# Value products of a head issued together, with the values as the weight, in four 32-column strips of TensorE

## The chip, the cores and the metric

The kernel runs on one core of one Trainium2 chip. The metric is the device time of one execution in microseconds. Before the change three runs gave a median of 1435.72 us (1429.53 to 1436.44). One more execution was profiled; it took 1441.45 us.

## The reference

One layer of a vision tower for 4 images of 512 tokens of width 256: a gated projection of the tokens, a class token put in front, differential attention, and a mixture of 64 experts. The change touches attention alone:

```python
h = concat([cls_tok, tok(x)], axis=1)                 # 4 x 513 x 256
x = layernorm(h)
# 16 heads; q1, q2, k1, k2 have 16 columns a head, v has 32
a1 = softmax(causal(q1 @ k1.T * scale)); a2 = softmax(causal(q2 @ k2.T * scale))
att = a1 - lam_full[head] * a2
y = att @ v                                            # 513 x 32 for each head
y = (y - mean(y)) / sqrt(var(y) + 1e-5) * (1 - LAMBDA_INIT)
h = h + y.reshape(4, 513, 512) @ Wc
h = h + experts(layernorm(h))                          # second stage
```

## The kernel before

The program has two stages, one after the other. The first makes the tokens and the attention and writes `h` and the attention's output to DRAM; the second routes the rows to the experts. The first stage starts with a prologue for image 0 (weights turned, tokens, q, k, v) and then runs one loop over *slots*. A slot is one query tile of 128 tokens of one head: `NQ` = 4 tiles a head, 16 heads and 4 images make `B * SLOTS` = 256 slots. The 513th query of an image (the tail) is computed apart. Query tile i sees i + 1 key tiles, so a head has 10 pairs of a query tile and a key tile.

Each engine's program is written out by hand and walks over the same slots, with fixed lags in slots: `L_ATT` = 5, `L_TURN` = 7, `L_TAKE` = 8, `L_PV` = 9, `L_Y` = 10. For tile c:

- TensorE, slot c: `scores` (L955, L957), both softmaxes' products and the causal mask, into PSUM banks 0 to 3. It waits until the exponentials of two slots before are done.
- VectorE, slot c: the negated row maximum (L761). ScalarE, slot c: two exponentials with row sums (L535).
- VectorE, slot c + 5: both softmaxes combined into `pr` (L770), with `coefs` for the head at its first tile (L686, L688).
- TensorE, slot c + 7: `turn`, i + 1 transposes of the combined tile (L967) into bank 5 (even tiles) or 7 (odd ones).
- slot c + 8: the turned tile copied to `att_t` in SBUF, even tiles by VectorE (L779), odd ones by ScalarE (L526).
- TensorE, slot c + 9: `values` (L982). The turned weights `att_t`, 128 columns, are TensorE's stationary operand, the 32 columns of `v` of the head are moved; i + 1 products are summed in columns 32 i to 32 i + 31 of bank `YB` = 4.
- VectorE, slot c + 10 of the last tile: `take_y` (L696) scales the head's four results out of PSUM into `yraw`. Every four heads, `centre`, `spread` and `scale_y` normalise them, with GpSimd for the squares and the power.

An f32 matmul is two passes in the trace, each a load of the stationary operand (PEld) and a matmul (PE); a transpose, and the products of q and k, are one.

Pieces of other work are hosted in the slots (`hosted`, `piece`): the next image's tokens, norms, q, k and v, this image's tail, and the output projection (`yt`, `pc`) of the image before, which may start at `PROJECT` = `L_Y` + 4. The last image hosts no work for a next one. In the last piece of q, k and v, and in some others, a weight narrower than the array occurs: L877 with one column is the value row of the 513th token.

```python
for sl in range(END):                                  # TensorE, L1004
    if sl < B * SLOTS: scores(sl)
    if sl in piece_at: run(*piece_at[sl], PIECE_BANK[sl % NQ])
    if 0 <= sl - L_TURN < B * SLOTS: turn(sl - L_TURN)
    if 0 <= sl - L_PV < B * SLOTS: values(sl - L_PV)
```

## Time and profile before

| | before |
|---|---|
| median of 3 runs (lowest, highest) | 1435.72 us (1429.53, 1436.44) |
| profiled execution, its own time | 1441.45 us |
| its span on the core | 1439.7 us |
| busy: TensorE matmuls, weight loads | 1139.8 us (79%), 888.8 us (62%) |
| busy: VectorE, ScalarE, GpSimd | 880.3 us (61%), 688.6 us (48%), 423.2 us (29%) |
| TensorE's granted clock, mean | 0.83 of full speed |

The span runs from the first instruction to the last. Matmuls are pipelined and their ends are modelled, so the busy time of a group of matmuls reaches into the next group; what a group keeps the engine from is read from its start to the next start. The granted clock is a share of 2.4 GHz; it has two levels, 1.0 and 0.5 (1.2 GHz), and a mean lies between them. The loop over the heads fills the span from about 100 to 822 us; the second stage begins at 846 us.

### The profile page before, as it was taken

Reading aid. Unit: us, or ns where it says so; the run is one execution under the profiler, and the core shown is the slowest. Engines: PE = TensorE matmul, PEld = TensorE weight load, DVE = VectorE, ACT = ScalarE, POOL = GpSimd, SP = SyncE. Lnnn points to the kernel's source line nnn. Section 1 sums busy time; section 2 is a strip of 40 time slices with the busy share of each in tenths; the row PEclk is TensorE's granted clock in tenths of the full one; section 3 lists DMA queues with packets and bytes.
Section 4 is the critical chain, followed back from the end, with each engine's and each line's share of the span. In section 5 each row is a group of like instructions: output and inputs, shape, how many; then the busy total and the mean of one; then the engine's idle time right before and its main releaser. Section 6 shows DMA issues by size and latency. Waiting matters only on the chain. (4 is left out here: it accounts for less than half of the span.)

```text
span 1439.7 us, 22486 instructions
## 1 busy us (share of the span) xinstructions
PE 1139.8 (79%) x6152; PEld 888.8 (62%) x6152; DVE 880.3 (61%) x2471; ACT 688.6 (48%) x2007; POOL 423.2 (29%) x436
## 2 busy tenths in 40 slices
PE   6889999999999999998999847542414999877780
PEld 5558765888667877667768735322303777766670
DVE  3336886767867768678668638887201444455666
ACT  2145456545555544546545312432312777666670
POOL 1000120011201101111011111777761667655561
PEclk8798789989899998888866565876756999989995
DMA  9194336723367233472211057222229555666555
GB/s 229 62 323 134 108 107 235 231 71 129 95 211 234 76 102 125 134 257 62 65 45 45 0 157 241 105 105 109 108 82 294 153 173 178 189 212 191 186 157 188
DMA packets 158828, 212.76 MB, mean 148 GB/s; under 512 B 33658, under 2 KB 113153, under 8 KB 156686
## 3 DMA queue, kind: packets, MB, share of 16 engines
q1 hardware_dynamic: 140810, 174.87, 38.9%
q0 software_dynamic: 15616, 34.72, 6.6%
q10 hardware_dynamic: 2312, 2.10, 0.4%
q8 instruction: 40, 0.66, 0.2%
q14 instruction: 50, 0.41, 0.1%
HBM read 110.34 MB, written 109.62 MB: 153 GB/s over the span
## 5 line engine op out<-in xcount | busy, mean ns | idle before, releaser
L535 ACT ACTIVATE pr<-ps,negm 128x128 f32<-128x128 f32 (+3 forms) x512 | 265.2, 524 | 296.7 <-DVE negm L761 295.9
L761 DVE TENSOR_REDUCE negm<-ps 128x2 f32<-128x256 f32 (+3 forms) x256 | 210.0, 820 | 100.1 <-PE ps L957 98.4
L1256 POOL DMA_INDIRECT y_rows<-x2t x192 | 189.8, 989 | 145.0 <-ACT x2t L1330 76.4
L982 PEld LDWEIGHTS ps<-v,att_t 128*128 128x128 f32 x1280 | 199.2, 228 | 7.6 <-issue 6.3
L420 POOL TENSOR_TENSOR ysq<-y 128x512 f32<-128x512 f32 (+1 forms) x20 | 20.8, 1038 | 619.7 <-DVE y L714 619.7
L955 PE MATMUL ps<-k,q 128*128 128x128 f32 (+3 forms) x512 | 197.0, 443 | 6.6 <-ACT pr L535 3.9
L982 PE MATMUL ps<-v,att_t 128*128 128x32 f32 x1280 | 195.7, 289 | 0.9 <-DVE yraw L696 0.9
L1249 POOL DMA_INDIRECT x_pages<-wres,slot x136 | 132.3, 973 | 66.2 <-issue 36.2
L1321 ACT COPY hsh<-wres 128x512 f32 x192 | 118.8, 619 | 63.3 <-issue 56.6
L967 PE MATMUL ps<-ident,pr 128*128 128x128 f32 x640 | 136.2, 319 | 9.3 <-DVE att_t L779 9.3
L770 DVE SCALAR_TENSOR_TENSOR pr<-pr,coef 128x128 f32<-128x128 f32 (+3 forms) x256 | 141.7, 555 | 2.3
L1737 PE MATMUL ps<-hsh,hid 128*128 128x256 f32 x384 | 129.1, 419 | 15.2 <-DVE hid L1583 10.6
L1724 PE MATMUL ps<-ident,x2t 128*128 128x128 f32 x384 | 83.6, 302 | 72.0 <-DMA x2t<-x_pages 72.0
L1724 PEld LDWEIGHTS ps<-ident,x2t 128*128 128x128 f32 x384 | 71.8, 200 | 98.4 <-issue 55.8
L1578 DVE COPY x2t<-ps 128x256 f32<-128x256 f32 x192 | 80.7, 421 | 81.0 <-PE ps L1724 79.1
L957 PE MATMUL ps<-causal,identb 128*128 128x128 bf16 x512 | 127.0, 253 | 0.0
L1731 PE MATMUL ps<-x2t,hsh 128*128 128x128 f32 x768 | 124.0, 286 | 0.2 <-DVE x2t L1578 0.2
L1583 DVE TENSOR_TENSOR hid<-x2t 128x128 f32<-128x128 f32 x192 | 56.2, 293 | 109.1 <-ACT x2t L1326 102.8
L955 PEld LDWEIGHTS ps<-k,q 128*128 128x128 f32 x512 | 116.4, 229 | 9.5 <-ACT pr L535 6.1
L967 PEld LDWEIGHTS ps<-ident,pr 128*128 128x128 f32 x640 | 91.0, 168 | 45.0 <-issue 24.7
L1731 PEld LDWEIGHTS ps<-x2t,hsh 128*128 128x128 f32 x768 | 109.5, 205 | 0.7 <-DVE x2t L1578 0.6
L535 ACT ACTIVATION_READ_ACCUMULATOR pr<-ps,negm 128x1 f32 x512 | 101.3, 198 | 0.0
(265 smaller groups left out, 1789.5 us busy)
## 6 DMA issues: line engine op xcount, KB each, us to landing
x_pages<-empty_row SPq DMA_DIRECT2D x48, 544.0 KB, 4.3
x2t<-x_pages SPq DMA_DIRECT2D x192, 128.5 KB
head_scratch<-qs SPq DMA_DIRECT2D x32, 512.0 KB, 3.9
head_scratch<-ks SPq DMA_DIRECT2D x32, 512.0 KB, 4.0
q<-head_scratch SPq DMA_DIRECT2D x128, 128.0 KB, 2.8
k<-head_scratch SPq DMA_DIRECT2D x64, 256.0 KB, 3.2
xraw<-in_x_dram SPq DMA_DIRECT2D x4, 2048.0 KB, 10.5
wres<-in_L_ffn_up_w_dram SPq DMA_DIRECT2D x8, 1024.0 KB, 12.3
```

The source lines that it names most:

```text
L535: e = nc.scalar.activation(pr[:, n % 2, m, po[i]:po[i] + nk], score_view(i)[:, m, :], ACT.Exp, bias=negm[:, n % 2, i, m:m + 1], accum_out= ...
L761: nc.vector.tensor_reduce(negm[:, n % 2, i, :], score_view(i), AX_X, ALU.max, negate=True).then_inc(max_sb, 1)
L770: nc.vector.scalar_tensor_tensor(out=pr[:, n % 2, 0, cut], in0=pr[:, n % 2, 1, cut], scalar=coef[:, n % 2, i:i + 1], in1=pr[:, n % 2, 0, cut],
L955: nc.tensor.matmul(dst[:, m, :], q4[:, n % QB, m, P * i:P * (i + 1)], k4[:, n % QB, 0:nk], start=True, stop=False)
L957: last = nc.tensor.matmul(dst[:, m, P * i:nk], identb[:, :], causal[:, :], start=False, stop=True)
L967: last = nc.tensor.transpose(ps[:, TP[c % 2], P * j:P * (j + 1)], pr[:, n % 2, 0, po[i] + P * j:po[i] + P * (j + 1)], ident[:, :])
L982: last = nc.tensor.matmul(ps[:, YB, VD * i:VD * (i + 1)], att_t[:, po[i] + P * j:po[i] + P * (j + 1)], v[:, b % 2, j, VD * n:VD * (n + 1)] ...
L1249: nc.gpsimd.indirect_dma_start(xs[:, :], bass.IndirectOffsetOnAxis(slot[0:m, t, j:j + 1].bitcast(U32), 0), xc[0:m, k, j, :], None).then_in ...
L1256: nc.gpsimd.indirect_dma_start(ys[:, :], bass.IndirectOffsetOnAxis(xg[:, u, IDW:IDW + 1].bitcast(U32), 0), y[:, i % WB, :], None, bounds_c ...
L1724: last = nc.tensor.transpose(ps[:, u % 2, P * c:P * (c + 1)], xg[:, u, c:D:DC], ident[:, :])
L1731: last = nc.tensor.matmul(ps[:, 2 + u % 2, 0:P], wst[:, u % WB, I * c:I * (c + 1)], xgt[:, u % 2, c, :], start=(c == 0), stop=(c == DC - 1))
L1737: nc.tensor.matmul(ps[:, 4 + u % 2, 0:D], hid[:, u % 2, :], wst[:, u % WB, DC * I:WC], start=True, stop=True).then_inc(down_ps, 1)
```

## The change

All ten products of a head are now issued in one group, after the head's last tile has been taken. The operands are exchanged: the 32 columns of `v` are the stationary operand and the 128 columns of the turned weights are moved. The result of query tile i, turned (32 x 128), lands on PSUM partitions 32 i to 32 i + 31, so the four query tiles lie in four strips of 32 columns of TensorE's array, and one bank of 128 x 128 holds a head. The order is by key tile, then query tile: strips 0, 1, 2, 3, 1, 2, 3, 2, 3, 3. ScalarE copies that bank to `yt_raw`, TensorE transposes it once (`back`) into the bank's next 128 columns, and `take_y` reads those.

`values` of head n stands in slot 4 n + 12, as its last tile did; the copy in slot 4 n + 13, behind the exponentials; `back` in slot 4 n + 14; `take_y` in slot 4 n + 15, two later than before, and `L_Y` with it. `att_t` gets a second place for a head's first tile. To make room, `first_row` and `cls_row` move into a tile shared with `tm`, on partition 32, and are set by VectorE; some semaphores are merged.

```diff
-        att_t = sb("att_t", [P, po[NQ]])
+        att_t = sb("att_t", [P, po[NQ] + P])
+        yt_raw = sb("yt_raw", [P, P])
...
-        tm = sb("tm", [H, H * VD])
+        tail_mix = sb("tail_mix", [VD + 1, H * VD])
+        tm = tail_mix[0:H, :]
+        cls_row = tail_mix[VD:VD + 1, 0:D]
+        first_row = tail_mix[VD:VD + 1, D:D + P]
...
-        L_ATT, L_TURN, L_TAKE, L_PV, L_Y = NQ + 1, NQ + 3, NQ + 4, NQ + 5, NQ + 6
+        L_ATT, L_TURN, L_TAKE = NQ + 1, NQ + 3, NQ + 4
+        L_PV, L_YTR, L_BACK, L_Y = L_TAKE + 1, L_TAKE + 2, L_TAKE + 3, L_TAKE + 4
...
+        def att_tile(n, i):
+
+            if i == 0 and n % 2:
+                return att_t[:, po[NQ]:po[NQ] + P]
+            return att_t[:, po[i]:po[i + 1]]
+
+        def head_due(sl, lag):
+
+            c = sl - lag
+            return c // NQ if 0 <= c < B * SLOTS and c % NQ == NQ - 1 else None
...
+            def turn_y(n):
+
+                act.wait_ge(pv_ps, n + 1)
+                wait(act, yb_ps, n)
+                nc.scalar.copy(yt_raw[:, :], ps[:, YB, 0:P]).then_inc(ytr_sb, 1)
...
-                    i = c % NQ
+                    n, i = divmod(c, NQ)
                     act.wait_ge(att_ps, c + 1)
-                    wait(act, pv_ps, c - NQ + 1)
-                    nc.scalar.copy(att_t[:, po[i]:po[i + 1]], ps[:, TP[1], 0:P * (i + 1)]).then_inc(attt_odd, 1)
+                    wait(act, pv_ps, n)
+                    nc.scalar.copy(att_tile(n, i), ps[:, TP[1], 0:P * (i + 1)]).then_inc(attt_odd, 1)
...
             nc.vector.memset(mv[:, :, :], 1.0).then_inc(dve_const, 1)
+            nc.vector.memset(first_row[:, 0:1], 1.0).then_inc(dve_const, 1)
+            nc.vector.memset(first_row[:, 1:P], 0.0).then_inc(dve_const, 1)
...
-                dve.wait_ge(pv_ps, NQ * (n + 1))
+                dve.wait_ge(yb_ps, n + 1)
                 nc.vector.tensor_tensor(yraw[:, NQ * (n % HG):NQ * (n % HG + 1), :],
-                                        ps[:, YB, 0:NQ * VD].rearrange("p (i d) -> p i d", d=VD),
+                                        ps[:, YB, P:P + NQ * VD].rearrange("p (i d) -> p i d", d=VD),
...
-                    wait(dve, pv_ps, c - NQ + 1)
-                    nc.vector.tensor_copy(att_t[:, po[i]:po[i + 1]], ps[:, TP[0], 0:P * (i + 1)]
+                    wait(dve, pv_ps, n - 1 if i == 0 else n)
+                    nc.vector.tensor_copy(att_tile(n, i), ps[:, TP[0], 0:P * (i + 1)]
...
-            def values(c):
-
-                (b, n), i = divmod(c // NQ, H), c % NQ
-                pe.wait_ge(attt_even if c % 2 == 0 else attt_odd, c // 2 + 1)
-                if n == 0:
-
-                    pe.wait_ge(v_sb, b * NR + (i + 1))
-                if i == 0:
-
-                    wait(pe, y_sb, c // NQ)
-                for j in range(i + 1):
-                    last = nc.tensor.matmul(ps[:, YB, VD * i:VD * (i + 1)], att_t[:, po[i] + P * j:po[i] + P * (j + 1)],
-                                            v[:, b % 2, j, VD * n:VD * (n + 1)], start=(j == 0), stop=(j == i))
+            def values(n):
+
+                b, hd = divmod(n, H)
+                pe.wait_ge(attt_even, NQ // 2 * (n + 1))
+                pe.wait_ge(attt_odd, NQ // 2 * (n + 1))
+                if hd == 0:
+
+                    pe.wait_ge(v_sb, b * NR + NQ)
+
+                wait(pe, y_sb, n)
+                for j in range(NQ):
+                    for i in range(j, NQ):
+                        last = nc.tensor.matmul(ps[VD * i:VD * (i + 1), YB, 0:P],
+                                                v[:, b % 2, j, VD * hd:VD * (hd + 1)],
+                                                att_tile(n, i)[:, P * j:P * (j + 1)], start=(j == 0), stop=(j == i))
                 last.then_inc(pv_ps, 1)
+
+            def back(n):
+
+                pe.wait_ge(ytr_sb, n + 1)
+                nc.tensor.transpose(ps[:, YB, P:2 * P], yt_raw[:, :], ident[:, :]).then_inc(yb_ps, 1)
...
-                if 0 <= sl - L_PV < B * SLOTS:
-                    values(sl - L_PV)
+                if head_due(sl, L_PV) is not None:
+                    values(head_due(sl, L_PV))
+                if head_due(sl, L_BACK) is not None:
+                    back(head_due(sl, L_BACK))
```

How it moves instructions is seen best in slots that host little. On TensorE before, from the end of a slot with a first tile on: `pr` is the combined tile that is turned, `v,att_t` the value products, `k,q` and `causal` the scores, `xt_tok` a hosted piece.

```order
L967 MATMUL ps<-ident,pr 128x128 x2
L982 MATMUL ps<-v,att_t 128x32 x4
L955 MATMUL ps<-k,q 128x256
L957 MATMUL ps<-causal,identb 128x128
L955 MATMUL ps<-k,q 128x256
L957 MATMUL ps<-causal,identb 128x128
L832 MATMUL ps<-xt_tok,w0t 128x256 x2
L832 MATMUL ps<-xt_tok,w1t 128x256 x2
L967 MATMUL ps<-ident,pr 128x128 x3
L982 MATMUL ps<-v,att_t 128x32
```

The same place of the changed kernel, on TensorE, behind the two transposes, in a head that hosts nothing there, up to the transpose back:

```order
L1003 MATMUL ps<-att_t,v 32x128 x10
L975 MATMUL ps<-k,q 128x256
L977 MATMUL ps<-causal,identb 128x128
L975 MATMUL ps<-k,q 128x256
L977 MATMUL ps<-causal,identb 128x128
L987 MATMUL ps<-ident,pr 128x128 x3
L975 MATMUL ps<-k,q 128x384
L977 MATMUL ps<-causal,identb 128x128
L975 MATMUL ps<-k,q 128x384
L977 MATMUL ps<-causal,identb 128x128
L987 MATMUL ps<-ident,pr 128x128 x4
L1011 MATMUL ps<-ident,yt_raw 128x128
```

The four products of the last tile have become ten, the single product behind the three transposes is gone, and one transpose stands behind the four.

On ScalarE before, the slots of a second and a third tile; `negm` is the negated maximum, `ks` and `v` belong to hosted pieces:

```order
L526 COPY att_t<-ps 128x256
L535 ACTIVATE pr,lsum<-ps,negm 128x256 x2
L470 ACTIVATE ks<-ps 128x512
L535 ACTIVATE pr,lsum<-ps,negm 128x384 x2
L486 COPY v<-ps 128x512
```

And of the changed kernel:

```order
L543 COPY att_t<-ps 128x256
L552 ACTIVATE pr,lsum<-ps,negm 128x256 x2
L532 COPY yt_raw<-ps 128x128
L481 ACTIVATE ks<-ps 128x512
L552 ACTIVATE pr,lsum<-ps,negm 128x384 x2
```

The copy to `yt_raw` stands behind the second tile's exponentials and ahead of that slot's hosted piece.

## Rows read from the trace of the kernel before

**Rows 1.** Busy time by stretch: PE, PEld, DVE, ACT, POOL, granted clock, DMA.

```profile
104.00:822.00 718.00, 680.21 (x3908) 534.09 (x3908) 522.59 (x1185) 379.45 (x1266) 79.59 (x44) 0.86 0.39 126
410.00:435.00 25.00, 24.60 (x130) 15.43 (x129) 16.42 (x35) 15.16 (x47) 0.00 (x0) 1.00 0.56 198
374.00:384.00 10.00, 7.69 (x60) 6.39 (x60) 9.82 (x23) 5.59 (x21) 2.51 (x2) 1.00 0.52 154
790.00:806.00 16.00, 15.79 (x74) 13.71 (x73) 13.88 (x34) 8.52 (x34) 3.94 (x2) 0.52 0.00 1
```

**Rows 2.** The same by 4 us, VectorE busy over 3.8.

```profile
160.00:164.00 4.00, 4.00 (x30) 3.54 (x29) 3.91 (x8) 1.77 (x4) 2.39 (x1) 1.00 0.29 82
...
796.00:800.00 4.00, 3.98 (x20) 3.51 (x20) 3.93 (x8) 2.78 (x8) 2.37 (x2) 0.50 0.00 0
```

**Rows 3.** Groups, 104 to 822 us: count, busy us, mean ns, idle before.

```profile
L982 PE MATMUL ps<-v,att_t 128*128 128x32 f32 x1279 | 195.4, 289 | 0.9 <-DVE yraw L696 0.9
...
L526 ACT COPY att_t<-ps 128x256 f32<-128x256 f32 x64 | 24.2, 379 | 5.0 <-PE ps L967 4.9
```

**Rows 4.** Timeline of TensorE at 2.4 GHz: start us, length us, what.

```profile
601.25 0.31 PE L982 MATMUL ps<-v,att_t 128*128 128x32 f32 x2
601.39 0.42 PE L955 MATMUL ps<-k,q 128*128 128x384 f32 x1
...
601.95 0.23 PE L957 MATMUL ps<-causal,identb 128*128 128x128 bf16 x1
602.02 1.94 PE L877 MATMUL ps<-wv,xt 128*128 128x512 f32 x4
603.79 0.60 PE L967 MATMUL ps<-ident,pr 128*128 128x128 f32 x4
604.23 0.53 PE L982 MATMUL ps<-v,att_t 128*128 128x32 f32 x4
604.60 0.47 PE L955 MATMUL ps<-k,q 128*128 128x512 f32 x1
...
605.27 0.23 PE L957 MATMUL ps<-causal,identb 128*128 128x128 bf16 x1
605.43 1.88 PE L877 MATMUL ps<-wv,xt 128*1 128x512 f32 x4
607.24 0.33 PE L967 MATMUL ps<-ident,pr 128*128 128x128 f32 x1
...
610.38 0.98 PE L982 MATMUL ps<-v,att_t 128*128 128x32 f32 x8
611.20 0.36 PE L955 MATMUL ps<-k,q 128*128 128x256 f32 x1
```

**Rows 5.** Timeline of TensorE at 1.2 GHz.

```profile
799.56 1.75 PE L982 MATMUL ps<-v,att_t 128*128 128x32 f32 x8
801.13 0.56 PE L955 MATMUL ps<-k,q 128*128 128x256 f32 x1
```

**Rows 6.** Timeline of the weight loads, one column wide.

```profile
605.43 0.09 PEld L877 LDWEIGHTS ps<-wv,xt 128*1 128x1 f32 x2
605.86 0.08 PEld L877 LDWEIGHTS ps<-wv,xt 128*1 128x1 f32 x1 [0.35 <-issue]
```

**Rows 7.** Timeline of a slot with a second tile, maximum to transposes.

```profile
611.92 0.69 DVE L761 TENSOR_REDUCE negm<-ps 128x2 f32<-128x512 f32 x1
...
613.47 0.20 ACT L535 ACTIVATION_READ_ACCUMULATOR pr<-ps,negm 128x1 f32 x1
...
614.65 0.60 PE L967 MATMUL ps<-ident,pr 128*128 128x128 f32 x4
```

**Rows 8.** Timeline of the loop's end.

```profile
818.52 3.89 PE L982 MATMUL ps<-v,att_t 128*128 128x32 f32 x18
...
818.76 0.59 ACT L526 COPY att_t<-ps 128x512 f32<-128x512 f32 x1 [3.16 <-PE ps L967]
```

**Rows 9.** Timeline of VectorE in the prologue, idle time before and what ended it.

```profile
7.28 0.69 DVE L556 TENSOR_TENSOR pr<-pr 128x512 f32<-128x512 f32 x1 [2.26 <-DMA cls_row<-in_cls_tok_dram]
```

More of the change, by code:

```diff
@@ L281, in left @@
                     "v": (v_sb, t * NR + (i + 1)), "tt": (tt_sb, t + 1), "tv": (tm_sb, t + 1), "ty": (ty_sb, t + 1),
-                    "so": (so_sb, t + 1), "ts": (texp_sb, 3 * t + 1), "yt": (yt_sb, t * NR + (i + 1)), "pc": (pc_sb, t * NR + (i + 1))}[kind]
+                    "so": (so_sb, t + 1), "ts": (texp_sb, 4 * t + 1), "yt": (yt_sb, t * NR + (i + 1)), "pc": (pc_sb, t * NR + (i + 1))}[kind]
         block = ctx.enter_context(nc.Block())
@@ L348, in _ @@
                 splits[1] += 1
-            sp.wait_ge(empty_sb, 2)
+            sp.wait_ge(pool_const, 13)
             for sl in range(B * SLOTS):
@@ L402, in _ @@
             nc.gpsimd.tensor_copy(identb[:, :], ident[:, :]).then_inc(pool_const, 1)
-            nc.gpsimd.memset(first_row[0:1, 0:1], 1.0).then_inc(pool_const, 1)
-            nc.gpsimd.memset(empty_row[:, :], 0.0).then_inc(empty_sb, 1)
-            pool.wait_ge(empty_sb, 1)
+            nc.gpsimd.memset(empty_row[:, :], 0.0).then_inc(pool_const, 1)
+            pool.wait_ge(pool_const, 12)
             nc.gpsimd.iota(empty_row[:, D:D + 1].bitcast(I32), [[0, 1]], base=YR, channel_multiplier=0
-                           ).then_inc(empty_sb, 1)
+                           ).then_inc(pool_const, 1)
             def norm_scale(t):
@@ L433, in _ @@
         def _(act):
-            act.wait_ge(dve_const, 6)
+            act.wait_ge(dve_const, 8)
             nc.scalar.activation(lam_s[:, :, :], lam_s[:, :, :], ACT.Exp).then_inc(lam_exp, 1)
@@ L482, in piece @@
                     act.wait_ge(v_ps, t * NR + (i + 1))
-                    wait(act, pv_ps, (t - 1) * SLOTS)
+                    wait(act, pv_ps, (t - 1) * H)
                     wait(act, tv_ps, t - 1)
@@ L508, in tail_exp @@
                 nc.scalar.activation(pt[:, S:T], self_s[:, :], ACT.Exp, bias=negt[:, 0:1]).then_inc(texp_sb, 1)
-                act.wait_ge(texp_sb, 3 * b + 2)
+                act.wait_ge(texp_sb, 4 * b + 2)
                 nc.scalar.activation(lt[:, 0:1], pt[:, S:T], ACT.Identity, bias=lt[:, 1:2]).then_inc(texp_sb, 1)
-                act.wait_ge(texp_sb, 3 * b + 3)
+                act.wait_ge(texp_sb, 4 * b + 3)
                 wait(act, tt_ps, b)
                 nc.scalar.copy(pt2[:, :], pt[2 * HS:3 * HS, :])
-                nc.scalar.copy(lt2[:, :], lt[2 * HS:3 * HS, 0:1]).then_inc(tcopy_sb, 1)
+                nc.scalar.copy(lt2[:, :], lt[2 * HS:3 * HS, 0:1]).then_inc(texp_sb, 1)
+            def turn_y(n):
+                act.wait_ge(pv_ps, n + 1)
+                wait(act, yb_ps, n)
+                nc.scalar.copy(yt_raw[:, :], ps[:, YB, 0:P]).then_inc(ytr_sb, 1)
             for k, (kind, i, t) in enumerate(prologue):
@@ L538, in _ @@
                     e.then_inc(exp_sb, 1)
+                if head_due(sl, L_YTR) is not None:
+                    turn_y(head_due(sl, L_YTR))
                 if sl in piece_at:
@@ L634, in piece @@
                     dve.wait_ge(ts_ps, 2 * t + 1)
-                    wait(dve, texp_sb, 3 * t)
+                    wait(dve, texp_sb, 4 * t)
                     nc.vector.tensor_copy(self_s[:, :], src[0:TC, 0:1]).then_inc(so_sb, 1)
@@ L754, in _ @@
             for sl in range(END):
-                c = sl - L_Y
-                if 0 <= c < B * SLOTS and c % NQ == NQ - 1:
-                    take_y(c // NQ)
+                if head_due(sl, L_Y) is not None:
+                    take_y(head_due(sl, L_Y))
                 if sl < B * SLOTS:
@@ L795, in _ @@
         def _(pe):
-            pe.wait_ge(pool_const, 13)
+            pe.wait_ge(pool_const, 11)
             for n, (raw, _) in enumerate(wt_jobs):
@@ L806, in _ @@
             pe.wait_ge(wt_odd, len(wt_jobs) // 2)
-            pe.wait_ge(dve_const, 6)
+            pe.wait_ge(dve_const, 8)
             pe.wait_ge(consts_in, 5 * 16)
@@ L842, in piece @@
                     if i == 0:
-                        last = nc.tensor.matmul(dst[0:m, 0:D], first_row[0:1, 0:m], cls_row[0:1, :], start=False,
+                        last = nc.tensor.matmul(dst[0:m, 0:D], first_row[:, 0:m], cls_row, start=False,
                                                 stop=True)
@@ L915, in piece @@
                     take_waits(dst)
-                    nc.tensor.matmul(dst[0:1, :], ones[0:H, :], tm[:, :], start=True, stop=True).then_inc(ty_ps, 1)
+                    nc.tensor.matmul(dst[0:1, :], ones[0:H, :], tm, start=True, stop=True).then_inc(ty_ps, 1)
                 elif kind == "yt":
```

26 lines of the change are left out of this document (11 added, 15 removed).

## The prediction

> **What bounds the kernel now.** I read the busy times by stretch first. From 104 to 822 us, the loop over the 64 heads, TensorE is busy for 680.21 of 718 us and VectorE for 522.59 [rows 1]. Inside it there are three regimes. From 410 to 435 us TensorE is full (24.60 of 25) at a granted clock of 1.00, which is 2.4 GHz, with VectorE at two thirds. From 374 to 384 us VectorE is full (9.82 of 10) and TensorE is not (7.69). From 790 to 806 us the clock is 0.52, so nearly all of it at the lower level of 1.2 GHz, and TensorE is full again (15.79 of 16). VectorE is over 95% busy in 38 of the 180 pieces of 4 us of the loop [rows 2] (the first and the last of them); TensorE is often full in these too. I therefore let four fifths of any TensorE time saved or added reach the end. It is an estimate, between 0.95 (680.21/718) and what remains if every one of the 38 were VectorE's alone (0.79).
>
> The mean clock of 0.86 means that 0.28 of the loop, 201 us, runs at 1.2 GHz. That stretches the value products: their passes are busy for 195.4 us [rows 3]. At 2.4 GHz the four groups of a head show 0.31 + 0.53 + 0.75 + 0.98 = 2.57 us in the same measure (0.75 for the group of six, between 0.53 and 0.98 in equal steps) [rows 4], 164.5 us for 64 heads. The stretch is 195.4/164.5 = 1.19, and I use it for what is added too.
>
> **What goes.** A value product is two passes, each a load of 128 columns of weight and a matmul of 32 columns. What a group takes from TensorE's time is the distance from its start to the next start [rows 4]: 0.14 for two passes (601.25 to 601.39), 0.37 for four, 0.82 for eight; by the same step of 0.11 per pass, 0.59 for six. One head: 1.92 us. At 1.2 GHz a group of eight takes 1.57 (799.56 to 801.13) [rows 5], about double.
>
> **What comes.** (a) Twenty passes per head with 32 columns of weight and 128 columns moving. The trace has no such pass, but its two sides. A 128-column f32 stream takes 0.11 us: four transposes last 0.44 (603.79 to 604.23). A narrow weight with 512 columns moving is no faster than a wide one: 605.43 to 607.24 is 1.81 for four passes, against 1.77 for the wide ones at 602.02 [rows 4]. So a pass costs 0.109, set by its columns, and all the question is how many run at once. No row shows two column strips side by side. Ends: none at once, 20 x 0.109 = 2.18; all four strips free of each other, the fourth strip's eight passes, 0.87. Between them lies what an engine gives that starts matmuls in their written order and lets only different strips overlap. The two passes of a product share a strip and follow each other, the next product starts beside the second pass, and so each product adds one pass length: ten, one more for the first, one more where strip 3 follows itself, 12 x 0.109 = 1.31. I take this: the rows show starts in order only.
>
> (b) Going into narrow tiles and out of them. From the mask product to a wide product is 0.07 us (601.95 to 602.02), to a narrow one 0.16 (605.27 to 605.43), so 0.09 more; on leaving, 1.81 less four passes of 0.43 leaves 0.09 [rows 4] (0.43 is how far apart two passes load there, 605.43 and 605.86 [rows 6]). Per head 0.18; nothing of it is free.
>
> (c) One more transpose per head, 0.11. Together 1.31 + 0.18 + 0.11 = 1.60, so 0.32 us less per head; for 64 heads, stretched by 1.19, 24 us of TensorE; four fifths of that is 19.5.
>
> (d) A copy per head on ScalarE. The nearest rows are a copy of 128x256, 379 ns, and nothing; ScalarE is busy 379.45 of 718 [rows 1, 3], so 64 x 0.38 = 24 us fit. The danger is not its length but that the transpose back waits for it, with the scores of the next slot queued behind on TensorE. The copy stands behind the exponentials of the slot's second tile. In a slot of that kind the scores end near 611.9, the maximum starts at 611.92, the second exponential's sum is read out until 613.67, and TensorE leaves its four transposes at 614.65 + 0.44 = 615.09 [rows 7]; the copy would be ready at about 614.1. The cover is a hosted product between, of 1.77 us like the one at 602.02. Without it, and with the 0.14 of values gone, TensorE would come at 613.2 and wait about 0.9 us; but the scores behind wait for the same exponentials anyway, so only copy and transpose, 0.5, are new. By the plan, 14 heads host nothing in both of these slots, 11 of them in the last batch: 7 us. I count half, 3 us, since TensorE's own path is twice as long there while it runs at 1.2 GHz. Bounds 0 and 64 x 0.5 = 32.
>
> (e) At the loop's end, the last 18 passes run at 1.2 GHz from 818.52 for 3.89 us, while ScalarE's last copy ends at 819.35 [rows 8]. In their place, all ten products start behind that copy, 0.83 later, and stand 12 x 0.22 + 0.36 + 0.38 (copy) + 0.22, 4.43 with the 0.83, and two hand-overs of some 0.2: 1 us more, on the path.
>
> (f) Nothing: take_y two slots later (the sums it scales by are kept for three heads), the projection pieces one slot later, and two memsets on VectorE, which there waits 2.26 us for a DMA [rows 9]. The doubled first tile of the transposed weights lets VectorE's copy for the next head go on; ScalarE's next copy now waits for all ten products, but the exponential behind it needs scores that TensorE issues after them, so it delays nothing that could start. SP's and GpSimd's queues are not passed by any of this.
>
> Sum: -19.5 + 3 + 1 = -15.5 us against the profiled execution's own 1441.45 (span 1439.7 and 1.75 around it): 1426. That execution lies 0.4% above the median of 1435.72, so the forecast for the median is 1420 us.
>
> A rule against the change: the loads in these rows start with the matmul before them. Two narrow loads come within 0.09 us of 605.43, while the first pass runs 0.43 [rows 6]; they share all 128 rows. The Trainium skill, "TensorE: Matmul & The Clock Gate", section "Part 3: Packing small matmuls — row/col tiling", says that a weight load runs beside a matmul under way only when their row groups differ. By it each of the 20 passes would pay its load alone, at 0.08 us a load 1.6 us a head, and the change would lose on its own. The trace disagrees within one strip, so I give it no price in the sum.
>
> **Rivals.** *Nothing overlaps.* Then a head pays 2.18 + 0.29 = 2.47 instead of 1.92: +0.55 x 64 x 1.19 x 0.8 = +33.5, with (d) and (e) +37.5, about 1473. For it: no row shows two passes at once, and twenty matmuls of 128 columns are more streaming than twenty of 32. Against: the four strips write different partitions and hold different weights. It decides where two strips' matmuls start over 0.1 us apart. Chance 0.18.
>
> *All strips free.* The head pays 0.87 + 0.29 = 1.16: -0.76 x 64 x 1.19 x 0.8 = -46, with (d) and (e) -42, about 1394. For it: a strip's chain is its own. Against: starts in order. Chance 0.14. The Trainium skill, "TensorEngine Tiling (Array Packing)", section "Key Properties", says that tiles operate independently, loads and matmuls alike; read fully, it gives this result, and no row here shows it.
>
> *The wait for the turned copy.* If ScalarE comes later than I read, as where VectorE is the late one, the scores behind the back-transpose wait in every head: +32 instead of +3, so -19.5 + 32 + 1 = +13.5, about 1449. It decides from 0.3 us of wait per head. For it: ScalarE stands behind VectorE's maximum there [rows 7]; against: TensorE is full for most of the loop. Chance 0.10.
>
> *The clock.* If the 201 us at 1.2 GHz shrink, TensorE gains up to half of them, but VectorE, busy 13.88 of 16 us there [rows 1], lets no more than 13% go: up to -26 beside the forecast, about 1400 for most of it. For it: the passes that were mostly weight loading become mostly matmuls; against: no row ties the level to that. Chance 0.10.
>
> **How the numbers follow.** The forecast itself 0.48, by itself from 1408 to 1432 (0.95 or 0.7 in place of 0.8, and (d) between 0 and 12). A kernel of this spread can be told from no change at 0.5%, 7 us. Faster by more: 0.39 of the forecast, all of the free strips (0.14) and of the clock (0.10), 0.63. Within 0.5%: 0.07 of the forecast and 0.05 of the two slow cases, 0.12. Slower: 0.25, the slow cases and a small rest of the forecast (0.02). The range is 1388 to 1460: it takes in the free strips and the wait, and leaves out most of "nothing overlaps".
>
> **What would show it.** The ten products' group: about 1.3 us from its first start to its last pass at 2.4 GHz, matmul starts in pairs 0.11 us apart, confirms (a); 2.2 or 0.9 names the rival. A gap of 0.09 us beyond a pass on either side of the group shows (b). TensorE's idle time ended by the copy's line shows (d): 3 us in all, or 30. A mean clock above 0.90 in the loop shows the clock's part. The forecast is wrong if the loop, first to last score, does not become 14 to 20 us shorter, or if another stage moves by more than 3 us.

## The result and the profile after

The changed kernel takes 1376.43 us (median of four runs, 1375.41 to 1379.11), the kernel before, run beside it, 1432.62 (four runs, 1429.16 to 1436.44): a ratio of 0.961, interval 0.9575 to 0.9645. The forecast was 1420 us with a range of 1388 to 1460; the time lies below the range, and the gain is more than twice the forecast one. The profiled execution has a span of 1373.7 us against 1439.7, 66.0 less, where the medians lie 56.2 apart: the execution profiled before took 1441.45 us, 9 above its median, and the one after was the fastest of its four. What is read from two traces, as the loop times below, can be off by some 9 us. Of the 66.0 us, 58.7 lie between the first and the last scores of the loop (718.5 us before, 659.8 after), 4.2 between the last scores and the end of the last `take_y`, the rest outside.

The stretch that answers to [rows 1], first of the kernel before over the same 636 us from its 104th on, then of the changed kernel over its whole loop but the ends. Columns: stretch, its length, busy us of PE, PEld, DVE, ACT, POOL with their instructions, granted clock, DMA share, GB/s.

```profile
104.00:740.00 636.00, 602.92 (x3493) 467.76 (x3493) 460.80 (x1050) 339.62 (x1131) 67.80 (x38) 0.88 0.42 138
```

```profile
104.00:740.00 636.00, 557.33 (x3861) 387.68 (x3859) 507.78 (x1147) 378.00 (x1298) 74.99 (x42) 0.94 0.43 141
640.00:740.00 100.00, 85.26 (x627) 59.54 (x627) 84.24 (x184) 64.30 (x227) 11.81 (x6) 0.87 0.20 59
```

Two things changed. TensorE is no longer full (557.33 of 636) and VectorE works 80% of the time, as more slots pass in the same stretch. And the granted clock is 0.94. From first to last scores the mean went from 0.866 to 0.945: the time at 1.2 GHz fell from 193 to 73 us. The place where this is largest is the last image, whose slots host no work for a next one. The last row above ends 6 us ahead of the last scores. The 100 us of the kernel before that answer to it are:

```profile
700.00:800.00 100.00, 92.22 (x507) 73.11 (x507) 76.20 (x165) 52.14 (x180) 15.07 (x8) 0.73 0.18 51
```

There TensorE was busier (92.22 against 85.26 of 100) and had a clock of 0.73 against 0.87: the busier stretch had the lower clock.

The ten products as a group, in the timeline of TensorE at 2.4 GHz (start us, length us, what; in brackets idle time before), to be read beside [rows 4]:

```profile
419.13 0.42 PE L987 MATMUL ps<-ident,pr 128*128 128x128 f32 x2
419.47 1.08 PE L1003 MATMUL ps<-att_t,v 128*32 128x128 f32 x20
420.49 0.38 PE L975 MATMUL ps<-k,q 128*128 128x256 f32 x1
```

From their start to the next start is 1.01 us (419.474 to 420.485 in the records), where the prediction took 1.31 and 0.09 for leaving, 1.40. The same 0.88 us cut into eight windows of 0.11 (the columns as above, of this line alone: PE, PEld, clock, DMA):

```profile
419.47:419.58 0.11, 0.11 (x4) 0.11 (x8) 1.00 0.94 354
419.58:419.69 0.11, 0.11 (x8) 0.11 (x10) 1.00 1.19 410
...
420.24:420.35 0.11, 0.11 (x4) 0.04 (x1) 1.00 0.92 335
```

In the first window four passes and eight loads are under way: the loads of both passes of four products start within 0.05 us (419.473 to 419.521 in the records). Passes last 0.27 us, so later windows count earlier waves too. The starts of the 20 passes of this group in the records, in ns from the first, broken at each wave:

```
0 7 14 20 | 134 140 147 154 | 249 256 263 | 359 365 372 | 474 481 | 584 590 | 699 | 809      (next matmul 1011)
```

That is 4, 4, 3, 3, 2, 2, 1, 1: each strip walks through its own passes (2, 4, 6 and 8 of them; the records name no strip, the split is read from these counts), about 0.11 us apart, and the group lasts as long as the fourth strip's eight. The eighth starts at 0.81; with one pass length that is 0.92, and 0.09 remain for leaving. Ahead of the group there is as much: the last transposition starts at 419.272 in the records, 0.11 later is 419.38, and the group starts at 419.474. Both are as forecast in (b).

What TensorE waits for, first before and then after (the view of waits: line, what released it, us in total, times, longest):

```profile
PE ps L967 <- DVE att_t L779: 5.4, 5, 2.3
...
PE ps L955 <- ACT pr L535: 3.1, 6, 1.3
```

```profile
PE ps L987 <- DVE att_t L799: 23.5, 26, 2.2
PE ps L975 <- ACT pr L552: 12.1, 15, 1.4
PE ps L1011 <- ACT yt_raw L532: 8.0, 12, 1.0
```

TensorE now waits for VectorE's copies (its turns, L987), for ScalarE's exponentials (its scores, L975) and for the turned copy (L1011). Its idle time between first and last scores rose from 41 to 86 us.

### The profile page after: what moved, and what is told of

It is laid out like the page before. It is cut to its first block and busy times, and to the rows that moved or that the text cites. A ratio compares the mean times of both kernels' runs of the same rounds, so it can differ in the third digit from the quotient of the medians.

```text
span 1373.7 us, 22731 instructions
## 1 busy us (share of the span) xinstructions
PE 1025.6 (75%) x6216; PEld 748.4 (54%) x6216; DVE 881.9 (64%) x2473; ACT 696.7 (51%) x2071; POOL 423.0 (31%) x434
## 5 line engine op out<-in xcount | busy, mean ns | idle before, releaser
L975 PE MATMUL ps<-k,q 128*128 128x128 f32 (+3 forms) x512 | 182.3, 416 | 17.1 <-ACT pr L552 12.5
L790 DVE SCALAR_TENSOR_TENSOR pr<-pr,coef 128x128 f32<-128x128 f32 (+3 forms) x256 | 149.5, 585 | 2.3
L987 PE MATMUL ps<-ident,pr 128*128 128x128 f32 x640 | 123.8, 295 | 26.8 <-DVE att_t L799 25.7
L975 PEld LDWEIGHTS ps<-k,q 128*128 128x128 f32 x512 | 106.9, 210 | 43.1 <-ACT pr L552 25.0
L977 PE MATMUL ps<-causal,identb 128*128 128x128 bf16 x512 | 120.0, 239 | 0.0
L987 PEld LDWEIGHTS ps<-ident,pr 128*128 128x128 f32 x640 | 81.3, 152 | 66.5 <-issue 31.1
L1760 PEld LDWEIGHTS ps<-x2t,hsh 128*128 128x128 f32 x768 | 106.5, 200 | 0.5 <-DVE x2t L1607 0.4
L1359 ACT COPY x2t<-ps 128x256 f32<-128x256 f32 x192 | 70.8, 369 | 31.9 <-DMA y_rows<-x2t 18.1
L1766 PEld LDWEIGHTS ps<-hsh,hid 128*128 128x128 f32 x384 | 59.3, 195 | 39.3 <-ACT x2t L1359 34.9
```

The source lines that it names most:

```text
L790: nc.vector.scalar_tensor_tensor(out=pr[:, n % 2, 0, cut], in0=pr[:, n % 2, 1, cut], scalar=coef[:, n % 2, i:i + 1], in1=pr[:, n % 2, 0, cut],
L975: nc.tensor.matmul(dst[:, m, :], q4[:, n % QB, m, P * i:P * (i + 1)], k4[:, n % QB, 0:nk], start=True, stop=False)
L977: last = nc.tensor.matmul(dst[:, m, P * i:nk], identb[:, :], causal[:, :], start=False, stop=True)
L987: last = nc.tensor.transpose(ps[:, TP[c % 2], P * j:P * (j + 1)], pr[:, n % 2, 0, po[i] + P * j:po[i] + P * (j + 1)], ident[:, :])
L1760: last = nc.tensor.matmul(ps[:, 2 + u % 2, 0:P], wst[:, u % WB, I * c:I * (c + 1)], xgt[:, u % 2, c, :], start=(c == 0), stop=(c == DC - 1))
L1766: nc.tensor.matmul(ps[:, 4 + u % 2, 0:D], hid[:, u % 2, :], wst[:, u % WB, DC * I:WC], start=True, stop=True).then_inc(down_ps, 1)
```

## Experiments

Theory S: the strips are free of each other, which saves TensorE 0.70 us a head (1.91 before; now 1.01, 0.09 and 0.11). Theory K: besides that, the kind of the passes matters, as the old ones are nearly all weight loading, and a loop with fewer of them is granted 2.4 GHz for longer. Rivals: the clock rises because TensorE has less to do; the passes overlap only as far as their written order lets them; a new wait takes part of the gain back. "Group" is TensorE's time for a head's value products from start to next start at 2.4 GHz, "loop" is first to last scores, "idle" TensorE's idle time in it.

| kernel | time us | ratio to before (95%) | group us | loop us | clock in it | idle us |
|---|---|---|---|---|---|---|
| before | 1432.62 | 1 | 1.91 | 718.5 | 0.866 | 41 |
| changed | 1376.43 | 0.961 (0.9575–0.9645) | 1.01 | 659.8 | 0.945 | 86 |
| e1 one strip | 1422.89 | 0.991 (0.9881–0.9939) | 2.30 | 710.1 | 0.959 | 63 |
| e2 by tile | 1378.49 | 0.9578 (0.9519–0.9637) | 1.26 | 663.4 | 0.960 | 82 |
| e3 twice | 1404.20 | 0.9765 (0.9708–0.9822) | 1.88 | 692.5 | 0.958 | 70 |
| e4 loads | 1416.25 | 0.9861 (0.9801–0.992) | 1.01 + 0.91 | 700.0 | 0.932 | 62 |
| e5 half old | 1403.84 | 0.9782 (0.9717–0.9848) | 1.01 | 692.0 | 0.850 | 61 |
| e6 back late | 1406.61 | 0.9809 (0.9743–0.9875) | 1.01 | 688.4 | 0.916 | 102 |
| e7 relief | 1372.44 | 0.9566 (0.9502–0.963) | 1.01 | 655.2 | 0.945 | 84 |
| e8 both | 1401.67 | 0.9763 (0.9695–0.983) | 1.01 | 684.6 | 0.923 | 101 |
| e9 again | 1378.44 | 0.961 (0.9561–0.9659) | 1.01 | 664.1 | 0.939 | 86 |
| e10 copy first | 1376.63 | 0.9608 (0.9559–0.9656) | 1.01 | 660.1 | 0.944 | 83 |
| e11 first, relief | 1370.69 | 0.9565 (0.9516–0.9614) | 1.01 | 655.2 | 0.951 | 85 |
| e12 wide old | 1390.07 | 0.9684 (0.9633–0.9736) | 1.91 | 671.2 | 0.977 | 62 |

The kernel before had a median of 1430.9 to 1438.8 us beside the other kernels; each ratio is to the runs beside it. Group, loop, clock and idle time are read from one execution of each.

**e1, one strip.** All ten products go to the first strip, so the values of three query tiles are left out.

```diff
-                        last = nc.tensor.matmul(ps[VD * i:VD * (i + 1), YB, 0:P],
+                        last = nc.tensor.matmul(ps[0:VD, YB, 0:P],
...
-                                                att_tile(n, i)[:, P * j:P * (j + 1)], start=(j == 0), stop=(j == i))
+                                                att_tile(n, i)[:, P * j:P * (j + 1)], start=(i == 0), stop=(j == NQ - 1))
```

> All ten products of a head go to strip 0 and are summed there in one place, so the values of three query tiles are left out; the work on every engine is otherwise that of the changed kernel. If the gain comes from strips that run beside each other, the twenty passes follow one another at 0.109 us and the group takes 2.27 us at 2.4 GHz from its first start to the next start, where the changed kernel's takes 1.01: 1.26 us a head, 81 us, of which about four fifths arrive, so 1435 to 1445 us. Rival on the clock: if the level of the clock follows the kind of TensorE's work and not how long it is, the mean granted clock of the loop stays near 0.94 and the time stays at 1420 to 1440 although TensorE has 0.5 us a head more to do than before the change; if only TensorE's time counts, the clock goes back to about 0.86 and the time is 33 us above before, near 1466.

```profile
420.45 2.37 PE L1003 MATMUL ps<-att_t,v 128*32 128x128 f32 x20
422.75 0.38 PE L975 MATMUL ps<-k,q 128*128 128x256 f32 x1
```

In TensorE's timeline the group is 2.30 us: twenty pass lengths of 0.11 and the 0.09 for leaving, so the loads are hidden and nothing else overlaps within a strip. The overlap of the strips is worth 46 us (1422.89 to 1376.43), or 43 by the two ratios. But this kernel, with 0.59 us a head more of TensorE's work than the kernel before, is still slightly faster than it (0.991), at a clock of 0.959. That can't come from work saved.

**e2, tile by tile.** The order of the products is by query tile, so that strip 3's four come last.

```diff
-                for j in range(NQ):
-                    for i in range(j, NQ):
+                for i in range(NQ):
+                    for j in range(i + 1):
```

> The ten products are issued query tile by query tile, so that strip 3's four products stand together at the end, in place of key tile by key tile. Theory of the prediction (passes start in their written order, only different strips overlap): 17 pass lengths, group of 1.95 us at 2.4 GHz, 0.94 us a head more than the changed kernel, 1415 to 1425 us. Rival (each strip takes its own passes, whatever stands ahead of them for other strips): group of 1.0 us, as long as strip 3's eight passes, and 1373 to 1381 us, the same as the changed kernel.

```profile
506.58 1.33 PE L1003 MATMUL ps<-att_t,v 128*32 128x128 f32 x20
507.84 0.38 PE L975 MATMUL ps<-k,q 128*128 128x256 f32 x1
```

1.26 us from start to next start, which is neither of the two lengths that were expected (1.95 and 1.0). The first six starts are 0, 6, 20, 133, 140 and 153 ns, three strips abreast. Read back from the end (1056 ns) by strip 3's spacing in the changed kernel, its first pass starts at 268 instead of 20 ns: 248 ns late, and the group is 248 ns longer (1259 against 1011). So the order costs what it keeps the longest strip from starting, and no more. The time is that of the changed kernel: 0.25 us a head, 16 us of TensorE, do not show at the end. Part of that may be paid for by the clock, as this loop was at 1.2 GHz for 53 us where the changed kernel's was for 73.

**e3, twice.** Every product is issued twice.

```diff
+                for _ in range(2):
```

> Every product is issued twice, the second round overwriting the first with the same values. TensorE's group grows by strip 3's second eight passes, 0.87 us, to 1.88 us at 2.4 GHz, with the switch into narrow tiles and the turn back 2.08 us a head, where before the change it was 1.92. If the gain of the change is TensorE's time alone, this kernel is not faster than before: 1433 to 1445 us, clock about 0.86 in the loop. If part of the gain is the clock, held up by products in place of weight loads, it stays well under before: 1400 to 1420 us at a clock of 0.93 or more.

```profile
454.20 1.95 PE L1004 MATMUL ps<-att_t,v 128*32 128x128 f32 x40
456.08 0.38 PE L975 MATMUL ps<-k,q 128*128 128x256 f32 x1
```

With 1.88 + 0.09 + 0.11 = 2.08 us a head TensorE has more to do than before the change (1.91), yet the kernel takes 34.6 us less than the kernel before beside it (0.9765 of 1438.8), and its loop has a clock of 0.958.

**e4, loads.** Four products in the old form (a 128-column load, 32 columns moved) stand behind the ten, their sum unused.

```diff
+                for j in range(NQ):
+                    last = nc.tensor.matmul(ps[:, YB, 2 * P:2 * P + VD], att_tile(n, 3)[:, P * j:P * (j + 1)],
+                                            v[:, b % 2, j, VD * hd:VD * (hd + 1)], start=(j == 0), stop=(j == NQ - 1))
```

> Behind the changed group stand four products more in the old form (128 columns of turned weights loaded, 32 columns of values moved) into unused columns of the same bank: eight passes at 0.11 us, 0.89 us a head at 2.4 GHz, the same length as the second round of the kernel with products issued twice, but made of loads. If only TensorE's time counts, both take the same within 5 us. If loads let the clock fall, this one is slower by 8 to 25 us, with a mean clock in the loop lower by 0.02 or more.

```profile
423.05 1.08 PE L1007 MATMUL ps<-v,att_t 128*128 128x32 f32 x8
423.96 0.36 PE L975 MATMUL ps<-k,q 128*128 128x256 f32 x1
```

They add 0.91 us a head (423.05 to 423.96), e3's second ten 0.87: nearly equal work. The clock is 0.932 here and 0.958 there, and this kernel is 12 us slower (1416.25 against 1404.20; the slowest run there took 1409.78, the fastest here 1413.74). So passes of the old form go with a lower clock.

**e5, half of the old.** In the kernel before, six of the ten products; the other four are left out.

```diff
-                for j in range(i + 1):
+                for j in range(i // 2 + 1):
...
-                                            v[:, b % 2, j, VD * n:VD * (n + 1)], start=(j == 0), stop=(j == i))
+                                            v[:, b % 2, j, VD * n:VD * (n + 1)], start=(j == 0), stop=(j == i // 2))
```

> The kernel before, with only six of a head's ten value products in their old form (one, one, two and two for the four query tiles), so four products a head are left out and the values are not whole. TensorE spends by the earlier rows about 1.02 us a head on them (0.14 + 0.14 + 0.37 + 0.37) instead of 1.92, which is close to the 1.01 of the changed kernel's group; there is no copy and no transposition back. Theory 'kind of work' (the old passes, nearly all weight loading, go with the lower clock): the clock rises only partly, to 0.88 to 0.91 in the loop, and the loop is 35 to 50 us shorter than before, 1385 to 1400 us. Rival 'amount of work' (the clock rises because TensorE has less to do a head): the clock is 0.94 or more as in the changed kernel, and the loop is as short as that one's or shorter, at most 1377 us.

```profile
104.00:740.00 636.00, 580.34 (x3176) 434.71 (x3177) 479.70 (x1101) 350.67 (x1174) 75.65 (x42) 0.87 0.42 140
```

The row is the stretch by engine. TensorE has as little to do for the values as in the changed kernel, and the clock did not rise at all: 0.850 in the loop, 208 us at 1.2 GHz; over the whole program it was 0.826 to 0.829 in its four runs and 0.826 to 0.845 in those of the kernel before. "Amount of work" falls. Theory K's 0.88 to 0.91 was missed as well (and its 1385 to 1400 by 4 us): the passes that remained are of the old form, and idle time went up (41 to 61 us), which e12 bears on below. The run measures one more thing: 0.89 us a head less of TensorE's work at a slightly lower clock shortens the loop by 26.5 us and the median by 32.7, although 0.89 x 64 x 1.19 is 68. Two fifths arrive, or nearly half, not four fifths.

**e12, the wide old form.** The kernel before, with one thing changed: each value product moves the 128 columns of the group of four heads instead of the head's 32. Loads, passes, order and waits stay.

```diff
-                                        ps[:, YB, 0:NQ * VD].rearrange("p (i d) -> p i d", d=VD),
+                                        ps[:, YB, :].rearrange("p (i d) -> p i d", d=P)[:, :, VD * (n % HG):VD * (n % HG + 1)],
...
-                    last = nc.tensor.matmul(ps[:, YB, VD * i:VD * (i + 1)], att_t[:, po[i] + P * j:po[i] + P * (j + 1)],
-                                            v[:, b % 2, j, VD * n:VD * (n + 1)], start=(j == 0), stop=(j == i))
+                    last = nc.tensor.matmul(ps[:, YB, P * i:P * (i + 1)], att_t[:, po[i] + P * j:po[i] + P * (j + 1)],
+                                            v[:, b % 2, j, P * (n // HG):P * (n // HG + 1)], start=(j == 0), stop=(j == i))
```

> The kernel before with the value products' moved operand widened from the 32 columns of the head to the 128 of its group of four heads; order, loads and number of passes stay, and the scaling reads the head's own 32 columns. By the earlier rows a pass of 128 columns takes 0.11 us, as long as one of these passes with its load, so TensorE's work at 2.4 GHz is nearly the same, 1.9 to 2.2 us a head. Theory 'kind of work' (the clock falls where TensorE mostly loads weights and moves few columns): the clock in the loop goes from 0.866 to 0.93 or more with nothing saved, and the time falls by 20 to 45 us, to 1390 to 1415. Rival 'amount of work': the clock stays within 0.02 of 0.866 and the time at 1425 to 1450.

```profile
524.55 0.61 PE L982 MATMUL ps<-v,att_t 128*128 128x128 f32 x4
524.92 0.48 PE L955 MATMUL ps<-k,q 128*128 128x512 f32 x1
...
528.95 1.06 PE L982 MATMUL ps<-v,att_t 128*128 128x128 f32 x8
529.76 0.36 PE L955 MATMUL ps<-k,q 128*128 128x256 f32 x1
...
104.00:740.00 636.00, 581.47 (x3731) 449.97 (x3730) 493.84 (x1129) 361.35 (x1211) 75.66 (x42) 0.98 0.43 141
```

These are its timeline and its stretch. From start to next start a group of four takes 0.37 and one of eight 0.81, as in [rows 4] (0.37, 0.82); over all groups at 2.4 GHz the medians are 143, 366, 589 and 813 ns in both kernels. None of TensorE's work at 2.4 GHz is saved, four times the columns are moved, and the loop is 47.3 us shorter (the median 44.6): 31 us of it at 1.2 GHz instead of 193. The clock alone, at a ratio of 0.968, does most of what the whole change does at 0.961. The loads are as wide as before, so that what goes with the low clock is the few columns moved, and not the loading that theory K names.

The traces also show when the level falls and when it comes back. A place that both kernels have, first before and then e12 (columns as in the stretches above):

```profile
308.80:312.80 4.00, 1.88 (x15) 1.44 (x14) 3.28 (x6) 1.98 (x6) 0.00 (x0) 1.00 0.27 73
312.80:323.00 10.20, 10.20 (x44) 9.19 (x42) 3.98 (x10) 4.88 (x16) 0.00 (x0) 0.50 0.07 23
```

```profile
297.20:301.20 4.00, 1.89 (x16) 1.45 (x14) 3.29 (x6) 1.98 (x6) 0.00 (x0) 1.00 0.22 69
301.20:304.60 3.40, 3.40 (x20) 3.40 (x19) 2.23 (x5) 2.58 (x9) 0.00 (x0) 0.50 0.24 73
```

The level falls behind the same idle time in both (1.88 and 1.89 us busy of 4). With the old passes TensorE then works without a gap and stays at 1.2 GHz for 10.2 us, with the wide ones for 3.4. Over the loop there are 18 such stretches before, 10.7 us long on average, 21 of 9.9 us in e5, 8 of 3.8 us in e12 and 15 of 4.9 us in the changed kernel. In the 4 us ahead of a fall TensorE was busy for 0.70 of the time before, 0.67 in e12 and 0.68 in the changed kernel, elsewhere at 2.4 GHz for 0.96, 0.92 and 0.88. The falls without idle time include those behind hosted products that move one column (L871, before at 258.2 us). So idle time stands ahead of most falls, and the kind of passes decides above all how long the level then stays low.

**e6, back late.** The transposition back and `take_y` one slot later.

```diff
-        L_PV, L_YTR, L_BACK, L_Y = L_TAKE + 1, L_TAKE + 2, L_TAKE + 3, L_TAKE + 4
+        L_PV, L_YTR, L_BACK, L_Y = L_TAKE + 1, L_TAKE + 2, L_TAKE + 4, L_TAKE + 5
```

> The changed kernel with the transposition back and the scaling that reads it one slot later. Theory 'the wait is on the path': the 23.1 us that TensorE idles ahead of the transposition for the copy's sake go nearly to nothing, and some 10 to 20 us reach the end: 1357 to 1367 us. Rival 'the wait only stands in for another': TensorE meets the waits for exponentials and for VectorE's copies instead, the idle time ahead of scores and of the turns grows by what goes here, and the time stays within 5 us of 1376.

```profile
PE ps L1003 <- DVE yraw L717: 26.0, 24, 2.4
PE ps L987 <- DVE att_t L799: 21.3, 13, 3.2
```

30 us slower, as neither theory expected: in its view of waits the next head's values (L1003) now wait for `take_y` (L717), since both use one PSUM bank. The wait for the copy is gone and a larger one has come. As a test of the copy's wait it is inconclusive; that was left to e10.

**e7, relief, and e8, both.** ScalarE takes the third tile's copy from VectorE (e7); with e6's edit as well (e8).

```diff
-                if 0 <= c < B * SLOTS and c % 2 == 1:
+                if 0 <= c < B * SLOTS and c % NQ:
...
-                if 0 <= c < B * SLOTS and c % 2 == 0:
+                if 0 <= c < B * SLOTS and c % NQ == 0:
```

> The changed kernel with the third tile's copy of turned weights (128x384) taken by ScalarE instead of VectorE, 64 copies of about 0.5 us. Theory 'VectorE is the new bound' (80% busy in the loop after, and TensorE's largest waits are for its copies and maxima): 10 to 25 us less, 1350 to 1366 us. Rival 'the wait goes round through ScalarE': ScalarE's exponentials, for which the scores wait, come later, and the time stays or rises by up to 10 us.

> The changed kernel with both edits: transposition back a slot later, third tile's copy on ScalarE. If VectorE bounds the loop and the wait ahead of the transposition is on the path, the gains add: 1340 to 1355 us. If each wait only stands in for another, it is within 8 us of 1376.

```profile
PE ps L976 <- ACT pr L553: 26.1, 29, 2.1
PE ps L988 <- DVE att_t L800: 10.8, 7, 2.2
PE ps L1012 <- ACT yt_raw L532: 7.6, 11, 1.0
```

In e7's waits VectorE's 23.5 us have become 10.8 and ScalarE's 12.1 have become 26.1; the sum of TensorE's idle time went from 86 to 84 us. The wait went round, and 1372.44 stands against 1376.43 and, in e9, 1378.44 of the changed kernel, with ratios whose intervals overlap. The 10 to 25 us did not come. e8 is e6 with a difference as small (1401.67 against 1406.61), and so is e11 beside e10: three times the relief goes with 4 to 6 us less, so that a gain of that size is likely, though no pair alone shows it by its ratios.

**e9, e10, e11.** The changed kernel again (e9); ScalarE's copy to `yt_raw` ahead of the exponentials instead of behind (e10); and with e7's edit (e11).

```diff
                     nc.scalar.copy(att_tile(n, i), ps[:, TP[1], 0:P * (i + 1)]).then_inc(attt_odd, 1)
+                if head_due(sl, L_YTR) is not None:
+                    turn_y(head_due(sl, L_YTR))
...
-                if head_due(sl, L_YTR) is not None:
-                    turn_y(head_due(sl, L_YTR))
```

> The changed kernel itself once more, on the chip of the two below: 1372 to 1380 us, as a measure of what 4 us between kernels of different jobs mean.

> The changed kernel with ScalarE's copy to yt_raw ahead of the second tile's exponentials instead of behind them; nothing else moves. In the changed kernel's timeline the copy starts where the exponentials end, and the transposition back follows it. Theory 'half of it only is on the path': the scores behind the transposition wait for the same exponentials in any case, so only copy and transposition themselves come off, 0.26 + 0.11 in the 32 heads with a wait: the 23.1 us of TensorE's idle time ahead of the transposition go to under 3, the idle time ahead of the scores grows by 10 to 15, and the time falls by 6 to 12 us. Rival 'all of it is on the path': 20 us less. Rival 'it delays the exponentials': the copy adds 0.26 us ahead of them in every head, and the time is the same or up to 5 us more.

> As e10, and the third tile's copy of turned weights on ScalarE instead of VectorE. If the loop is held by VectorE's share of each slot, 5 to 15 us less than e10; if the relief only turns waits for VectorE into waits for ScalarE, as the earlier run of it alone suggests, within 4 us of e10.

```profile
PE ps L987 <- DVE att_t L799: 26.6, 26, 2.2
PE ps L975 <- ACT pr L554: 15.5, 27, 1.4
```

e10's waits: the one for the copy is gone, those for the exponentials and for VectorE's copies are 3.4 and 3.1 us longer, and 1376.63 us stand beside e9's 1378.44, the intervals nearly equal. The expected 6 to 12 us were wrong; no price of the wait can be seen. (The 23.1 us that the expectations of e6 and e10 name add the loads' 13.8 to the matmuls' 9.3, which counts one wait twice.) e11 has the lowest median, 1370.69; its interval overlaps e9's, so that it beats the changed kernel is likely, not shown.

## Why the prediction missed

**(a) The group: the step that failed first.** 1.31 was taken, on the ground that the rows showed starts in written order only; 0.92 came. Every row of [rows 4] has all of its passes on the full array's columns, or in one strip, and says nothing on four. The end "all four strips free", 0.87, was the right one; it had a chance of 0.14 as a rival. The Trainium skill, "TensorEngine Tiling (Array Packing)", section "Key Properties", says that tiles run their loads and matmuls independently of each other: the trace agrees, with four first passes within 20 ns. The rule of the Trainium skill that loads run beside a matmul only with other row groups ("TensorE: Matmul & The Clock Gate", "Part 3: Packing small matmuls — row/col tiling"; the section also lets a load for the background weight buffer go ahead) does not hold here as the prediction put it: all 20 loads share the 128 rows, and in one strip alone (e1) twenty passes take 2.30 us with their loads.

**The clock: the step that cost most.** The factor 1.19 carried the clock of the kernel before over to the kernel after. e12 shows that this clock came with the very passes that the change removes: with the same work in the same time, and 128 columns moved for each load instead of 32, the time at 1.2 GHz goes from 193 to 31 us and the loop loses 47.3 us. The rival on the clock named this reason, and priced it at up to -26 with a chance of 0.10, because VectorE's 13.88 of 16 us [rows 1], one row of the last image, was read as a floor for the whole 201 us. The two good rivals were also priced apart, though one edit sets off both; together they would have given 1394 - 26 = 1368.

**The share of four fifths.** It was taken from TensorE's busy share, and was too high. e5 gives two fifths to nearly half (26.5 us of the loop, 32.7 of the median, of 68). From e12 to the changed kernel, 0.70 us a head of TensorE's work go, 45 us, and the loop is 11.4 us shorter; idle time is up by 24 us and the time at 1.2 GHz by 42. With the right group and e5's share the work saved is worth, as an estimate, 0.70 x 64 x 1.19 x 0.4 = 21 us, or 26 with nearly half, where 19.5 were forecast: two errors that nearly cancelled, by luck, and left the clock as most of the miss. The prediction's own mark for the clock, a mean above 0.90 in the loop, was reached (0.945).

**(b) and (c)** held: 0.09 on either side of the group, and where nothing waits the transposition starts 0.11 behind the tile's last one, as counted, with the scores 0.03 behind it. Behind a wait it takes 0.08 (424.87 to 424.95 below).

**(d) The copy.** The wait was put too low, and no price of it can be seen. Its slot in the timeline, to be read beside [rows 7]:

```profile
424.10 0.47 ACT L552 ACTIVATE pr<-ps,negm 128x256 f32<-128x256 f32 x1
...
424.46 0.20 ACT L552 ACTIVATION_READ_ACCUMULATOR pr<-ps,negm 128x1 f32 x1
424.55 0.26 ACT L532 COPY yt_raw<-ps 128x128 f32<-128x128 f32 x1
424.87 0.33 PE L1011 MATMUL ps<-ident,yt_raw 128*128 128x128 f32 x1 [1.02 <-ACT yt_raw L532]
424.95 0.48 PE L975 MATMUL ps<-k,q 128*128 128x512 f32 x1
```

The copy takes 0.26 us (0.38 was taken) and TensorE idles 1.02 ahead of the transposition, as forecast for a slot without a hosted product (0.9). From 104 to 760 us the matmuls idle 9.3 us there, where 3 were counted. But the scores behind wait for the same exponentials, and in e10, without the wait, the time is the same within the noise.

**(e) The end of the loop** was forecast 1 us longer and is 4.2 shorter: from the last scores to the end of the last `take_y` 16.4 us before (806.38 to 822.74), 12.2 after (746.32 to 758.48). The reason lies in the stretches, before and after, and in the end of the changed kernel's timeline:

```profile
806.40:823.00 16.60, 16.01 (x78) 15.26 (x77) 7.21 (x17) 3.95 (x11) 0.00 (x0) 0.50 0.00 1
```

```profile
746.00:758.50 12.50, 10.01 (x88) 6.64 (x86) 8.94 (x24) 5.49 (x16) 0.65 (x1) 0.76 0.00 0
```

```profile
755.70 0.59 ACT L543 COPY att_t<-ps 128x512 f32<-128x512 f32 x1 [0.64 <-PE ps L987]
...
756.39 1.08 PE L1003 MATMUL ps<-att_t,v 128*32 128x128 f32 x20 [0.61 <-ACT att_t L543]
...
758.19 0.29 DVE L717 TENSOR_TENSOR yraw<-ps,rc 128x128 f32<-128x128 f32 x1 [2.09 <-PE ps L1011]
```

The forecast priced the last group and what hangs on it at 1.2 GHz, 4.0 us from the end of ScalarE's last copy to `take_y`. It ran at 2.4 GHz, in 1.9 (756.29 to 758.19). e12, with the old passes and 2.4 GHz throughout, takes 11.2 us from the last scores to the end of `take_y`, so that the clock alone would account for the difference.

**(f)** was forecast to cost nothing, and the runs did not try its parts singly. From the last scores to the program's end it is 633.3 us before and 627.4 after, of which 4.2 are the loop's end of (e); the other kernels lie between 624.5 and 631.3.

**What bounds it now** is, as far as these runs show, no single engine. In the loop TensorE is 88% busy, VectorE 80, ScalarE 59, and the slots form a ring: scores wait for the exponentials of two slots before, these for the maximum, this for scores. e7 and e10 each took one wait away and found all or nearly all of its time again in another.

**What stays open:** why the level falls where it does, and why it comes back later with these passes. e12, e5 and e4 show that the loop's clock goes with the kind of passes, and they compare two forms only. No run changed TensorE's idle time alone. That it matters too is likely: among the kernels with the new passes, e6 and e8 have the most idle time (102 and 101 us) and the lowest clocks (0.916 and 0.923). Nor did a run separate what holds each slot of the ring.

## What to carry to other kernels

Where the granted clock stays low while TensorE looks full, look for passes that load a wide weight and move few columns, and try first to move more columns in the same time: here that alone gave 45 us for two changed statements. Look also at what stands ahead of each fall. Four narrow products with results on different strips run abreast, and the group is as long as its longest strip; begin that strip early. A saving on an engine that others follow closely is worth what one run with the work left out shows, not its share of busy time.

## What was not expected of the hardware

- 128 columns moved instead of 32 behind a 128-column load cost no time at 2.4 GHz (813 ns for eight passes either way) and raised the clock of the loop from 0.866 to 0.977.
- The two passes of an f32 product do not hold up other strips: first passes of four strips start 7 ns apart, later passes of a strip 0.11 us. The Trainium skill, "TensorE: Matmul & The Clock Gate", "Part 3: Packing small matmuls — row/col tiling", puts the step between strips at about 4 ns.
- Strips run ahead of the written order only so far: with strip 3's products last, the group takes 1.26 us instead of 1.01.
- A full TensorE can have a low clock: before, 92.22 of 100 us busy at 0.73 of full speed (700 to 800 us); after, 85.26 of 100 at 0.87.
- Idle time stood ahead of most falls of the level, and the passes behind went with how long it stayed low: 10.2 us with 32 columns moved and 3.4 us with 128, behind the same 1.9 us busy of 4.
